# Graph network kernel: attribute scores moved to the setup, lane one-hots stored once and loaded later, more late stores

## The edit

Three parts. (1) The score `e @ ew_w.T` of both layers is computed in the setup by TensorE from the attributes in a transposed copy `attr_t`, an added input; ScalarE copies the results from PSUM, stores them and issues the loads, and SyncE loads them back as `z[0]` and `z[1]`. The products and sums on VectorE in `leaders` and `peaks` go. (2) GpSimd stores late from turn 18 in the first layer and 16 in the second (before: none, and 18); a part of the clearing of `row_starts` moves to the second layer. (3) The first layer's `peaks` stores the edge-wise one-hots and the first `lookups` the lane-wise ones; the second layer's `peaks`, both `sums_by_src` and the three other `lookups` load them in place of making them.

```diff
-KEPT_EARLY = (NBATCH // RING, NBATCH // RING * 3 // 4)
-EXP_AFTER = (NBATCH // RING * 3 // 4, NBATCH // RING // 2)
 assert NBATCH % RING == 1
+QUARTERS = P // R
+SPAN = P * BT // QUARTERS
+TURNS = NBATCH // RING
+FIRST_TURNS = (TURNS + 1) // 2
+assert TURNS % 2 == 1
+KEPT_EARLY = (TURNS * 3 // 4, TURNS * 16 // 25)
+EXP_AFTER = (TURNS * 16 // 25, TURNS * 11 // 25)
...
+        lane_hots = dram("lane_hots", [P, W * P], BF16)
+        edge_hots = dram("edge_hots", [P, W * P], BF16)
+        term_rows = dram("term_rows", [2 * QUARTERS, EP // QUARTERS], F32)
...
+                    for r in range(RING):
+                        sp.wait_ge(terms_out[r], 16 * ((NBATCH - 1 - r) // RING + 2))
+                    for k in range(2):
+                        sp.dma_start(z[k][:, :], term_rows[k * QUARTERS:(k + 1) * QUARTERS, :].rearrange("q m -> (q m)")
+                                     .rearrange("(p t) -> p t", p=P)).then_inc(terms_back, 16)
+                    sp.wait_ge(terms_back, 32)
...
+                    def load(b, r):
+                        act.dma_start(attr_in[:, r], attr_t[:, bass.ds(b * SPAN, SPAN)]).then_inc(attr_loaded[r], 16)
+
+                    def copy(b, r, turn):
+                        act.wait_ge(terms_ready, b + 1)
+                        act.wait_ge(terms_out[r], 16 * turn)
+                        act.activation(terms[:, r], terms_p[r % 2][0:2 * QUARTERS, :], ACT.Copy).then_inc(terms_copied, 1)
+                        act.wait_ge(terms_copied, b + 3)
+                        act.dma_start(term_rows[:, bass.ds(b * SPAN, SPAN)], terms[:, r]).then_inc(terms_out[r], 16)
+
+                    for b in range(RING + 1):
+                        if b:
+                            copy(b - 1, b - 1, 1)
+                        load(b, b % RING)
+                    with act.Fori(0, TURNS - 1) as i:
+                        for u in range(1, RING + 1):
+                            copy(i * RING + (u + RING - 1), (u - 1) % RING, i + 2)
+                            load(i * RING + (u + RING), u % RING)
+                    for b in range(NBATCH - 1, NBATCH):
...
+                    def attr_terms(b, r, turn):
+                        pe.wait_ge(attr_loaded[r], 16 * turn)
+                        pe.wait_ge(terms_copied, b + 1)
+                        pe.matmul(terms_p[r % 2][0:2 * QUARTERS, :], v_q[:, :, :].rearrange("p k q -> p (k q)"),
+                                  attr_in[:, r], start=True, stop=True).then_inc(terms_ready, 1)
...
+                    over_batches(pe, attr_terms, 0, FIRST_TURNS)
+                    add_batch(0, 0, start=True)
+                    with pe.Fori(0, TURNS // 2) as i:
+                        for u in range(1, 2 * RING + 1):
+                            add_batch(i * (2 * RING) + u, u % RING)
+                            if u % 2 == 0:
+                                attr_terms((i + FIRST_TURNS) * RING + u // 2, u // 2 % RING, i + (FIRST_TURNS + u // 2 // RING + 1))
+                    for b in range(NBATCH - RING, NBATCH):
+                        add_batch(b, b % RING, stop=b == NBATCH - 1)
...
+        def keep_first(act, got, gathered, kept, begin, end):
+
+            keep(act, got, gathered, kept, begin, end, 0)
+
+
+        def keep_second(act, got, gathered, kept, begin, end):
+
+            rest = TURNS - KEPT_EARLY[0]
+            if begin == 0:
+                keep(act, got, gathered, kept, 0, rest, KEPT_EARLY[0] * RING)
+                begin = rest
+            if begin < end:
+                keep(act, got, gathered, kept, begin, end, None)
...
-                def edge_terms(dve, maxima):
-                    dve.sem_inc(prod_ready, RING)
-                    dve.sem_inc(terms, 2)
-
-                    def batch(b, r, turn):
-                        dve.wait_ge(att_in[r], turn * 16)
-                        dve.wait_ge(terms, b + 1)
-                        dve.tensor_tensor(prod[:, r % 2], att[:, r], mid(v[:, 0, 1:R + 1], [P, BT, R]), ALU.mult)\
-                           .then_inc(prod_ready, 1)
-                        maxima(b, r)
-                        dve.wait_ge(prod_ready, b + (RING + 1))
-                        dve.tensor_reduce(z[0][:, bass.ds(b * BT, BT)], prod[:, r % 2], AX.X, ALU.add).then_inc(terms, 1)
-
-                    over_batches(dve, batch)
...
+        def stream_hots(sp, slots, arrived, used):
+
+            def load(b, r):
+                sp.dma_start(slots[:, r], edge_hots[:, bass.ds(b * (BT * P), BT * P)]).then_inc(arrived[r], 16)
+
+            for b in range(RING):
+                load(b, b)
+            used(0)
+            load(RING, 0)
+            with sp.Fori(0, TURNS - 1) as i:
+                for u in range(1, RING + 1):
+                    used(i * RING + u)
+                    load(i * RING + (u + RING), u % RING)
...
+                    if fresh:
+                        def store(b, r, turn):
+                            sp.wait_ge(lo_ready, b + 1)
+                            sp.dma_start(edge_hots[:, bass.ds(b * (BT * P), BT * P)], hot_lo[:, r]).then_inc(lo_moved[r], 16)
+
+                        over_batches(sp, store)
+                        for r in range(RING):
+                            sp.wait_ge(lo_moved[r], 16 * ((NBATCH - 1 - r) // RING + 2))
+                    else:
+                        stream_hots(sp, hot_lo, lo_moved, lambda b: sp.wait_ge(grid, b * 2 + 6))
...
-                        onehot_rows(dve, hot_lo[:, k], lo_pair, b, P).then_inc(lo_ready, 1)
+                        if fresh:
+                            dve.wait_ge(lo_moved[r], 16 * turn)
+                            onehot_rows(dve, hot_lo[:, r].rearrange("p (t l) -> p t l", l=P), lo_pair, b, P).then_inc(lo_ready, 1)
...
+                    def load(b, r):
+                        own = bass.ds(b * (BT * P), BT * P)
+                        if fresh:
+                            sp.dma_start(los[:, r], lo_rows[own].partition_broadcast(P)).then_inc(los_in[r], 16)
+                        else:
+                            sp.dma_start(hot_t[:, r], lane_hots[:, own]).then_inc(los_in[r], 16)
+
+                    def used(b, r):
+                        if fresh:
+                            sp.wait_ge(t_ready, b + (RING + 1))
+                            sp.dma_start(lane_hots[:, bass.ds(b * (BT * P), BT * P)], hot_t[:, r]).then_inc(hot_kept[r], 16)
+                        else:
+                            sp.wait_ge(found_ready, b * 2 + 6)
...
-                        dve.wait_ge(los_in[r], 16 * turn)
-                        dve.wait_ge(found_ready, b * 2 + 2)
-                        dve.tensor_scalar(hot_t[:, k], los[:, r], lane[:, 0:1], None, ALU.is_equal).then_inc(t_ready, 1)
+                        if fresh:
+                            dve.wait_ge(los_in[r], 16 * turn)
+                            dve.wait_ge(hot_kept[r], 16 * turn)
+                            dve.wait_ge(found_ready, b * 2 + 2)
+                            dve.tensor_scalar(hot_t[:, r], los[:, r], lane[:, 0:1], None, ALU.is_equal).then_inc(t_ready, 1)
...
+                    stream_hots(sp, hot_lo, lo_in, lambda b: sp.wait_ge(added, b + 3))
...
-                        onehot_rows(dve, hot_lo[:, k], lo_pair, b, P).then_inc(lo_ready, 1)
...
+                lookups(block, over, n + 5, tag, pair[:, :, :].rearrange("p k b -> p (k b)"), 2, found[:, :, :], tag == 0)
...
+                lookups(block, over, n + 8, f"i{tag}", peak[:, :], 1, top[:, :].unsqueeze(2), False)
```

More of the change, by code:

```diff
@@ L231, in gnn_kernel @@
             hist = pb("hist", [P, NB], F32, c)
+            rel_q = sb("rel_q", [D, QUARTERS, R], F32, c)
+            v_q = sb("v_q", [P, 2, QUARTERS], F32, c)
+            attr_in = sb("attr_in", [P, RING, SPAN], F32, c)
+            terms = sb("terms", [2 * QUARTERS, RING, SPAN], F32, c)
+            terms_p = [pb(f"terms_p{j}", [P, SPAN], F32, c) for j in range(2)]
+            v_ready, terms_ready, terms_copied, terms_back = (sem(f"t_{n}") for n in ("v", "re", "co", "ba"))
+            attr_loaded = [sem(f"t_lo{r}") for r in range(RING)]
+            terms_out = [sem(f"t_ou{r}") for r in range(RING)]
             edges_in, small_in, made = sem("edges_in"), sem("small_in"), sem("made")
@@ L251, in _ @@
                     sp.dma_start(ew[:, 1:2], c2_ew_w.rearrange("a d -> d a")).then_inc(small_in, 16)
+                    for q in range(QUARTERS):
+                        sp.dma_start(rel_q[:, q], rel_w).then_inc(small_in, 16)
                     for k, b in enumerate((c1_ai_b, c1_aj_b, c1_ew_b, c2_ai_b, c2_aj_b, c2_ew_b)):
@@ L565, in store @@
                 act.dma_start(wide[:, bass.ds(b * BT, BT), :], got[:, r]).then_inc(kept[r], 16)
-                if clear:
+                if clear is not None:
                     for half in range(2):
-                        act.dma_start(blank[:, bass.ds(b * BT + half * HB, HB), :],
+                        act.dma_start(blank[:, bass.ds((b + clear) * BT + half * HB, HB), :],
```

(92 more changed lines are left out.)

92 lines of the change are left out of this document (45 added, 47 removed).

## The computation

```python
def _kgconv(x, src, dst, e, W, b, ai_w, ai_b, aj_w, aj_b, ew_w, ew_b):
    x = x @ W.T + b
    x_i = x[dst]
    x_j = x[src]
    alpha = x_i @ ai_w.T + ai_b + (x_j @ aj_w.T + aj_b) + (e @ ew_w.T + ew_b)
    alpha = jax.nn.leaky_relu(alpha, NEG_SLOPE)
    m = jax.ops.segment_max(alpha, src, num_segments=N_NODES)
    ex = jnp.exp(alpha - m[src])
    s = jax.ops.segment_sum(ex, src, num_segments=N_NODES)
    alpha = ex / (s[src] + 1e-16)
    msg = alpha * (x_j + e)
    out = jax.ops.segment_sum(msg, dst, num_segments=N_NODES)
    return jax.nn.relu(out)

e = r @ rel_w.T + rel_b          # r: 206250 x 32, e: 206250 x 64
x = _kgconv(feat, src, dst, e, ...)
x = jax.nn.relu(x)
x = _kgconv(x, src, dst, e, ...)
```

## The kernel as it stood

| what | value |
|---|---|
| median of 3 runs | 8350.24 us (8350.01 to 8352.21) |
| the profiled execution: time, span | 8335.39 us, 8333.6 us |
| busy: PE, DVE, ACT, POOL | 3924.0, 6378.9, 1124.6, 5520.6 us |
| `prod<-att,v` L740 and `z<-prod` L744, first layer's leaders, busy | 73.9 and 73.4 us |
| `g_prod<-g_att,v` L822 and `z<-g_prod` L825, first layer's peaks, busy | 69.1 and 69.3 us |
| `sums<-u_val,u_lo` L996, matmuls of 202 batches, busy | 435.9 us |
| ACT: copy of 64 x 896 from PSUM; DMA issue `flow<-got` | 0.91; 0.34 us |
| POOL busy in 2500 to 2700, in 2700 to 2760 | 159.69 (132 instructions), 0 us |
| x_los, `flow` and stored rows, per DMA | 512, 528 and 776 KB |

### Its profile

How to read it: one execution, slowest core, us unless ns; L and a number is a source line. 1 busy time by engine, 2 the same in 40 slices (tenths; PEclk the granted TensorE clock), 3 DMA queues, 4 the chain that set the end, 5 groups by cost and what they waited for, 6 DMA issues and landing times. The chain is left out here.

```text
span 8333.6 us, 151283 instructions
## 1 busy us (share of the span) xinstructions
PE 3924.0 (47%) x47300; PEld 3210.4 (39%) x47300; DVE 6378.9 (77%) x10212; ACT 1124.6 (13%) x1254; POOL 5520.6 (66%) x5188
## 2 busy tenths in 40 slices
PE   5555766666677000387866576400033333333331
PEld 4544544565566000265656566400022222222221
DVE  8698999999999998199999999999424444444442
ACT  0000000000000676000000000277301111111110
POOL 0377777788777000577778877777337777777776
PEclk9999965677555555555577655555555555555555
DMA  1265444455257776242245326799413333333332
GB/s 53 50 184 148 127 115 115 139 175 156 74 159 232 268 276 232 32 109 51 47 129 156 100 46 197 234 324 324 158 39 79 79 79 79 78 79 79 78 79 55
DMA packets 580247, 1086.07 MB, mean 130 GB/s; under 512 B 176366, under 2 KB 281364, under 8 KB 580170
## 3 DMA queue, kind: packets, MB, share of 16 engines
q1 hardware_dynamic: 298986, 699.06, 25.8%
q0 software_dynamic: 168864, 186.13, 12.5%
q10 hardware_dynamic: 112320, 200.03, 6.6%
HBM read 689.72 MB, written 394.99 MB: 130 GB/s over the span
## 5 line engine op out<-in xcount | busy, mean ns | idle before, releaser
L550 POOL DMA_INDIRECT got<-table,src_i x3232 | 3686.3, 1141 | 985.2 <-issue 985.2
L1462 POOL DMA_INDIRECT e_got<-b_table,e_index x1616 | 1526.3, 945 | 499.4 <-issue 401.5
L1499 DVE TENSOR_TENSOR e_pre<-e_a,e_got 128x256 f32<-128x256 f32 x404 | 174.2, 431 | 1098.1 <-DMA e_got<-b_table,e_index 1080.1
L1545 PE MATMUL e_tp<-ident,e_pre 128*128 128x128 f32 x808 | 277.4, 447 | 1143.6 <-DVE e_pre L1499 1143.6
L949 PE MATMUL fp<-pp,x_t 128*128 128x98 bf16 x9696 | 610.0, 237 | 343.5 <-DVE x_t L912 343.5
L949 PEld LDWEIGHTS fp<-pp,x_t 128*128 128x128 bf16 x9696 | 576.2, 116 | 377.3 <-issue 377.2
L1253 DVE TENSOR_TENSOR_SCAN s_run<-s_same,msg 128x1552 f32<-128x1552 bf16 x202 | 684.1, 3387 | 7.0
L1217 ACT ACTIVATE acc<-s_run 128x1552 f32<-128x1552 f32 x202 | 602.2, 2981 | 325.1 <-DVE s_run L1253 325.1
L1545 PEld LDWEIGHTS e_tp<-ident,e_pre 128*128 128x128 f32 x808 | 117.1, 204 | 1218.2 <-issue 654.1
L1110 PE MATMUL segps<-ident,last 128*97 128x128 f32 x2 | 1.0, 500 | 1206.0 <-PEq L130 1206.0
L868 PE MATMUL gp<-g_val,g_lo 128*128 128x49 bf16 x9696 | 564.3, 214 | 0.0
(11 more groups left out here) (262 smaller groups left out, 8492.1 us busy)
## 6 DMA issues: line engine op xcount, KB each, us to landing
rows<-acc SPq DMA_DIRECT2D x202, 776.0 KB, 3.9
s_back<-flow SPq DMA_DIRECT2D x202, 528.0 KB, 4.9
x_los<-lo_rows SPq DMA_DIRECT2D x202, 512.0 KB, 3.8
x_losi<-lo_rows SPq DMA_DIRECT2D x202, 512.0 KB, 4.7
flow<-got ACTq DMA_DIRECT2D x174, 528.0 KB
got<-table,src_i POOLq DMA_INDIRECT x3232
row_starts<-zero ACTq DMA_DIRECT2D x202, 256.0 KB
s_att<-in_edge_attr SPq DMA_DIRECT2D x202, 256.0 KB, 5.1
```

Source lines behind the costliest of these rows:

```text
L550: pool.indirect_dma_start(got[:, r, t], None, table, bass.IndirectOffsetOnAxis(ap=src_i[:, b * BT + t:b * BT + t + 1], axis=0)).then_inc(g ...
L1462: pool.indirect_dma_start(got[:, u, t], None, b_table, bass.IndirectOffsetOnAxis(ap=index[:, u, t:t + 1], axis=0)).then_inc(gathered[u], 16)
L1545: last = pe.transpose(tp[u % 2][:, t // 2 * P:(t // 2 + 1) * P], pre[:, u, t:t + 2].rearrange("p t f -> p (t f)"), ident[:, :])
```

## Expected

VectorE was taken to bound nearly every stage from setup through both convolutions. First layer's 440 us less 55 of setup gives 385; plus 65 in the second, less 25 for transfers, 425: 7920 us, between 7790 and 8030.

## Timing with the edit

The kernel now needs 1.2% less time.

The changed kernel takes 8246.68 us (median of 4 runs, 8243.37 to 8250.72) beside 8351.22 us before on the same chip: ratio 0.9875, 95% interval 0.9858 to 0.9892. It is 104 us faster; 430 were forecast, and the time lies outside the range. The profiled execution's span is 8248.8 us; DVE's busy time fell from 6378.9 to 5612.6 us, by 766, where the groups that went add up to some 900. A group's busy time overstates what its engine gets back.

The account below looks back on a forecast made before the run.

Parts of the forecast that it names:

- the setup's price: Setup: ScalarE's estimated 1.6 us a batch, 53 batches ahead of the histogram, half hidden by VectorE's work: about 55 us added.
- First layer: First layer: VectorE's saving counts because late stores let messages overlap the gathers; about 440 us gained.
- the edge terms: First layer's leaders and peaks: score products and sums leave VectorE, 285 us of the gain.
- 45 had been taken off: First layer's sums: TensorE's 2.2 us a batch against VectorE's 2.0, and 512 KB landing in each, cost 45 us.
- Second layer: Second layer: 409 us leave VectorE, but GpSimd's gathers run almost to the end, so only 65 us are gained.
- a shorter tail: Second layer's end: 20 us of store, load and scan must follow the last gather, so about 30 us gained.
- quicker gathers: Second layer: GpSimd's gathers, 1.36 us apart beside messages, perhaps quicken as VectorE idles; 35 us gained.
- Transfers in each other's way: Whole change: transfers hinder one another, 25 us taken off the summed gain of 450.
- strongest way to no gain: Both layers: 512 KB streams saturate DMA, gathers slow by a fifth, some 460 us each, ending near 8400; same 0.02, slower 0.02.

## Afterwards

### Why the prediction was wrong: the setup grew by 354 us, some 250 of them from loads issued one at a time

**The step that failed: the setup's price.** The prediction put ScalarE's work at 1.6 us a batch (a copy, two DMA issues), let half of it hide behind VectorE, and came to 55 us (its own figures, 53 batches at 1.6 us with half hidden, give 42). It added up one engine's own times, which holds only if the loads are already under way. The setup grew by 354 us (histogram's end 272.0 to 626.1). In the changed code each load of the transposed attributes is issued only after the copy of the batch ahead of it, so a load's landing (2.7 us from issue to matmul), two matmuls (1.87), the copy (0.59) and the issues follow one another: some 5.7 us a batch where 1.6 was put, 101 times. TensorE also does the first 53 batches ahead of the histogram, so VectorE waited 242 us in one piece. With the loads issued four ahead, and nothing else changed, the kernel took 7977.4 us, ratio 0.9574 (0.9558 to 0.9589) to the kernel before, where the changed kernel's is 0.9875: that is 250 us of the shortfall, and both layers kept their length. This is the main cause of the 326 us missed (8246.7 us measured, 7920 forecast), and of why a change that shortens the two layers by 386 and 79 us makes the kernel only 104 us faster.

With the loads ahead the setup is still 108 us longer than before. The first histogram matmul starts 41 us later (128.6 against 87.2), behind the first 53 batches of scores; this is the part that the prediction counted. The histogram itself takes 67 us more, which it put at nothing: one pair of score matmuls (1.87 us) and the 32 matmuls of two histogram batches (3.3) share TensorE at some 5.1 us, where two batches took 3.7 before.

**First layer: right in mechanism, 54 us too high.** It forecast that VectorE bounds the layer and that late stores let messages overlap the gathers: -440, measured -386 (-415 with the discount for transfers). With late stores put back to none in the first layer the kernel took 8564.6 us, and the layer gained 51 us, not 386. With the scores alone put back on VectorE the layer grew by 224 of those 386. Of the miss, 38 us are at the exponent, the softmax's `exp`, which ScalarE computes between its stores: VectorE waited 39.7 us there in one piece, 1.7 in the kernel before, since ScalarE had to store the 65th batch first (below, its waits for the exponent of both layers, before and after). With the scores back on VectorE, which then comes there later, they are 3.4 us again.

```profile
DVE parts_c L598 <- ACT z L1070: 3.4, 2, 1.7
```

```profile
DVE parts_c L693 <- ACT z L1185: 41.4, 2, 39.7
```

The Trainium skill says in "PSUM — Partial Sum Buffer", section "Engine vs sequencer instructions", that ScalarE's queue is strict first in, first out; the traces agree, since no store was issued in the 170 us in which ScalarE stood at the second layer's exponent when that layer made its one-hots again.

The rest of the miss shows when the layer is divided by the start of each stage's main operation on VectorE, in both traces. The stages that lost the edge terms, the leaders and the peaks, gave 119 and 149 us, 17 short of the 285 forecast. The sums gave 83 us where 124 left VectorE, and the lookups of one value with the step ahead of them 68 where 76 did. So about 48 us were lost in these two, and 45 had been taken off: the size was right by luck. The reason given was TensorE at 2.2 us a batch and a landing of 512 KB. In the changed kernel TensorE's matmuls for the sums took 1.4 us a batch (284.5 / 202), and the first layer's sums went at VectorE's own 2.12 us; what was lost there is mostly its wait for `u_blk`, which the operation that left had filled.

**Second layer: right.** It forecast that GpSimd's last gather sets the end, so that 409 us less VectorE work would be worth about 65, 30 from a shorter tail and 35 from quicker gathers; measured 79. Counted from the layer's start, VectorE reached the messages 328 us earlier, and the layer ended only 79 earlier. The tail from the last gather's start to the layer's end went from 63.2 us to 21.5, and the last gather, from the layer's start, came 37 us earlier. With 198 us of that VectorE work put back and ScalarE's stores moved ahead by four batches, the layer grew by 38 us only and the tail stayed at 21.1. That GpSimd stores late from turn 16 and not 18 in this layer was not tried apart.

**Transfers in each other's way**, for which 25 us were taken off, and the saturation that the prediction named as its strongest way to no gain: with loads ahead the streams stay in place and the ratio is 0.9574, near 7995 us where the kernel before takes 8351, 75 from the forecast 7920. Gathers slowed by a fifth did not come: GpSimd's gathers of both layers are busy 3653.2 us, and 3686.3 in the kernel before. What the transfers cost elsewhere was not measured apart.

**The rest, +26 us**, lies in the edge convolution, which the change does not touch. It stands in the one trace of the changed kernel alone: the kernels of the five experiments, which share its code there, have 2400 to 2403 us as the kernel before has 2399. GpSimd's gathers there lasted 959 ns on the mean in that trace, and 944 to 946 in the other six, which over 1,616 gathers makes 23 of the 26 us (before, then after):

```profile
L1462 POOL DMA_INDIRECT e_got<-b_table,e_index x1616 | 1526.3, 945 | 499.4 <-issue 401.5 <-ACT e_index L1579 97.9
```

```profile
L1577 POOL DMA_INDIRECT e_got<-b_table,e_index x1616 | 1549.6, 959 | 499.7 <-issue 420.3 <-ACT e_index L1694 79.3
```

That trace was taken where the kernel before takes 8351 us, the other six where it takes 8332 to 8335. So the 26 us are not put down to the change; why these gathers were slower there stays open.

### What to carry to other kernels

A ring of buffers is not lookahead: read in which order the engine that issues the loads meets its other waits, and if a load stands behind the copy of the batch ahead, price the batch as the whole chain (issue to landing, matmul, copy, issue), here 5.7 us and not 1.6. Then ask what else the engine in that chain has to do: TensorE's share with the histogram cost another 67 us. Work moved off the engine that bounds a stage gains only where the next limit allows: ask first when the gathers end, and what must follow the last of them. An engine that both stores and computes in one queue turns a late input of its computation into a stall of whoever needs its stores: GpSimd stood 78 us for a buffer when the second layer made its one-hots again, and 157 us in the first layer when the scores were back on VectorE.

### What the runs showed of the hardware that was not expected

**GpSimd's gathers fell into step with VectorE's batch in the sums.** The prediction hoped that gathers would quicken as VectorE has less to do. In the changed kernel's sums they slowed. VectorE's and GpSimd's timelines of after in that stage:

```profile
4602.48 0.57 DVE L701 TENSOR_TENSOR u_blk<-iota_b,blk_pair 128x800 bf16<-128x800 bf16 x1
...
4603.26 1.41 DVE L832 TENSOR_TENSOR u_val<-u_blk,a_vp 128x2400 bf16<-128x2400 bf16 x1 [0.21 <-DVE u_blk L701]
4603.69 1.80 POOL L623 DMA_INDIRECT got<-table,src_i  x1 [0.30 <-issue]
4604.59 0.57 DVE L701 TENSOR_TENSOR u_blk<-iota_b,blk_pair 128x800 bf16<-128x800 bf16 x1
...
4605.37 1.41 DVE L832 TENSOR_TENSOR u_val<-u_blk,a_vp 128x2400 bf16<-128x2400 bf16 x1 [0.21 <-DVE u_blk L701]
4605.80 1.80 POOL L623 DMA_INDIRECT got<-table,src_i  x1 [0.30 <-issue]
```

Each gather lasts 1.80 us and starts 2.11 us after the one before, exactly VectorE's period; beside an idle VectorE a gather takes 0.94 to 0.95 and starts each 1.25. Before, with `u_lo` made there too, two gathers fitted into a VectorE period of 2.94 us (1.47 each):

```profile
2300.03 1.01 POOL L550 DMA_INDIRECT got<-table,src_i  x1 [0.30 <-issue]
2300.14 0.58 DVE L606 TENSOR_TENSOR u_blk<-iota_b,blk_pair 128x800 bf16<-128x800 bf16 x1
...
2300.62 1.23 DVE L606 TENSOR_TENSOR u_lo<-iota_b,lo_pair 128x2048 bf16<-128x2048 bf16 x1
2301.34 1.32 POOL L550 DMA_INDIRECT got<-table,src_i  x1 [0.30 <-issue]
2301.76 1.41 DVE L764 TENSOR_TENSOR u_val<-u_blk,a_vp 128x2400 bf16<-128x2400 bf16 x1
2302.97 1.01 POOL L550 DMA_INDIRECT got<-table,src_i  x1 [0.30 <-issue]
```

So in that stage a gather became dearer when VectorE's batch became shorter. In the second layer's sums 108 gathers ran in the 226 us after and 203 in the 298 us before; at 1.47 us each, 226 us would have held some 154, and 46 more gathers at 1.25 are an estimated 57 us of an earlier last gather. The other thing that is new there is the one-hots' stream, which keeps the DMA engines 80% busy; against it as the cause stands that beside the messages of after, at 89%, GpSimd starts a gather or a store each 1.35 us (296 in 400 us). The Trainium skill, "SBUF — State Buffer", section "Who interferes with whom", says that a VectorE instruction with two SBUF inputs contends with a GpSimd instruction that reads SBUF; the trace is in line with it, as `u_val` and `u_blk` have two inputs each in SBUF and the gather reads its index list there. That this is the cause is not shown: no run here took these operations away alone.

**TensorE's granted clock.** In after it stands at 1.00 (the upper level, 2.4 GHz) while TensorE is busy for a third of the time, and also from 500 to 600 us, where it is busy 87%; with loads ahead it stands at 0.50 (the lower level, 1.2 GHz) while TensorE is busy throughout the histogram. First after, then the kernel with loads ahead, in windows:

```profile
200.00:300.00 100.00, 31.78 (x34) 1.73 (x34) 0.00 (x0) 9.98 (x17) 0.00 (x0) 1.00 0.16 48
```

```profile
140.00:380.00 240.00, 239.65 (x1628) 153.44 (x1627) 156.76 (x190) 27.83 (x47) 0.00 (x0) 0.50 0.20 55
```

Yet 32 histogram matmuls last 3.28 us at 502 us in after and 3.31 at 201 us with loads ahead, and the pair of score matmuls 1.87 in both, but 1.02 at 56 us with loads ahead, where the granted clock is 1.00 too (56 to 62 us). So the granted clock alone did not tell a matmul's time here; why is open.
